# Down products of eight expert pairs in split form

### What is the reference?

```python
shared = jax.nn.silu(xf @ Ws_up) @ Ws_down
# cw: the weight of each token for each expert, zero outside its best 8
h = jax.nn.silu(jnp.einsum('td,edf->etf', xf, W_up))
y = jnp.einsum('etf,efd->etd', h, W_down)
routed = jnp.einsum('etd,te->td', y, cw)
g = silu(shared + routed)
```

### What does the change do?

The down products of pairs 10 to 17 become three products of high and low parts, as the up products are. The down weights of these pairs are split once, in the first sequence. For each such pair ScalarE copies `prod` into `ph` (float32r) one step after the weighting, VectorE subtracts `ph` from `prod` into `pl` two steps after it, and the products read `ph` and `pl`, rings of five. A slot of `prod` that held such a pair is free after the subtraction and no longer after the down product. Down products 4 and 5 move one step later, 6 one step earlier, 10 to 14 and 16 one step later.

```diff
-DEPTH = 7
+DEPTH, PARTS = 7, 5
+SPLIT_PAIRS = range(10, 18)
...
-        DOWN_SLOT = [2, 3, 4, 4, 5, 6, 8, 9, 11, 12, 12, 13, 15, 16, 16, 18, 19, 20, 20, 20, 24, 24, 24, 25, 26,
+        DOWN_SLOT = [2, 3, 4, 4, 6, 7, 7, 9, 11, 12, 13, 14, 16, 17, 17, 18, 20, 20, 20, 20, 24, 24, 24, 25, 26,
                      27, 30, 31, 31, 32, 33, 35, 35]
...
+        DOWN_SPLIT_AT = [9, 11]
...
+            def high(b, p):
+                k = p - SPLIT_PAIRS[0]
+                prod_ready.wait(act, b, p)
+                after_parts_use(act, b, k)
+                act.activation(ph[:, k % PARTS, :], prod[:, p % DEPTH, :], ACT.Copy).then_inc(high_ready.sem, 1)
...
                     if p:
                         activate(b, p)
+                    if p - 1 in SPLIT_PAIRS:
+                        high(b, p - 1)
...
+                yield DOWN_SPLIT_AT[0]
...
+                act.activation(dn_hi[:, :, :], dn[:, SPLIT_PAIRS[0]:SPLIT_PAIRS[0] + NS, :], ACT.Copy).then_inc(s_down_hi, 1)
...
+            def low(b, p):
+                k = p - SPLIT_PAIRS[0]
+                high_ready.wait(dve, b, k)
+                after_parts_use(dve, b, k)
+                dve.tensor_tensor(pl[:, k % PARTS, :], prod[:, p % DEPTH, :], ph[:, k % PARTS, :].bitcast(F32),
+                                  ALU.subtract).then_inc(low_ready.sem, 1)
...
                     if p:
                         weigh(b, p)
+                    if p - 2 in SPLIT_PAIRS:
+                        low(b, p - 2)
...
+                dve.tensor_tensor(dn_lo[:, :, :], dn[:, SPLIT_PAIRS[0]:SPLIT_PAIRS[0] + NS, :], dn_hi[:, :, :].bitcast(F32),
+                                  ALU.subtract).then_inc(s_down_lo, 1)
...
+                if p in SPLIT_PAIRS:
+                    k = p - SPLIT_PAIRS[0]
+                    low_ready.wait(pe, b, k)
+                    if b == 0 and k == 0:
+                        pe.wait_ge(s_down_lo, 1)
+                    mm3(bank[Y_BANK][:, :], dn_hi[:, k, :], dn_lo[:, k, :], ph[:, k % PARTS, :], pl[:, k % PARTS, :],
+                        start=False, stop=False).then_inc(down_done.sem, 1)
+                    return
```

More of the change, by code:

```diff
@@ L92, in build @@
         dn = sb("dn", [P, NP + 1, D])
+        NS = len(SPLIT_PAIRS)
+        dn_hi, dn_lo = sb("dn_hi", [P, NS, D], F32R), sb("dn_lo", [P, NS, D], F32R)
         wp_hi, wp_lo = sb("wp_hi", [P, w_proj.shape[1]], F32R), sb("wp_lo", [P, w_proj.shape[1]], F32R)
@@ L143, in build @@
         prod = sb("prod", [P, DEPTH, T])
+        ph, pl = sb("ph", [P, PARTS, T], F32R), sb("pl", [P, PARTS, T], F32R)
         gate_t = sb("gate_t", [P, T])
@@ L237, in build @@
         s_setup = sem("setup_made")
+        s_down_hi, s_down_lo = sem("down_high_parts_made"), sem("down_low_parts_made")
         s_passed = sem("lone_waits_passed")
@@ L275, in build @@
         prod_ready = signal("weighted_hidden_ready", NP)
+        high_ready, low_ready = signal("high_part_ready", NS), signal("low_part_ready", NS)
         down_done = signal("down_product_done", NQ)
@@ L336, in after_use, with after_parts_use @@
         def after_use(eng, b, p):
-            if p >= DEPTH:
-                down_done.wait(eng, b, p - DEPTH)
+            q = p - DEPTH if p >= DEPTH else max(q for q in range(NQ) if (q - p) % DEPTH == 0)
+            split = q in SPLIT_PAIRS
+            after(low_ready if split else down_done, eng, b if p >= DEPTH else b - 1,
+                  q - SPLIT_PAIRS[0] if split else q)
+        def after_parts_use(eng, b, k):
+            if k >= PARTS:
+                down_done.wait(eng, b, SPLIT_PAIRS[k - PARTS])
             else:
-                down_done.wait_previous(eng, b, max(q for q in range(NQ) if (q - p) % DEPTH == 0))
+                down_done.wait_previous(eng, b, SPLIT_PAIRS[max(m for m in range(NS) if (m - k) % PARTS == 0)])
         def first(b):
@@ L558, in _ @@
                       grown_ready, decay_ready, affexp_ready, cw_kept, ss_ready, ygt_ready,
-                      u_read, gate_ready):
+                      u_read, high_ready, gate_ready):
                 s.start(act)
@@ L711, in splits_left @@
                     split_high(n, SPLITS[n][0], SPLITS[n][1])
+                yield DOWN_SPLIT_AT[0]
+                for i in range(2):
+                    act.wait_ge(s_down[i], 16)
+                act.activation(dn_hi[:, :, :], dn[:, SPLIT_PAIRS[0]:SPLIT_PAIRS[0] + NS, :], ACT.Copy).then_inc(s_down_hi, 1)
             into = Mixer(merge(scan(0), enter(1), splits_left()))
@@ L729, in _ @@
                       top8_ready, replaced_ready, route_step, smask_ready, xdt_ready, yint_ready, y_ready,
-                      state_ready, s_kept, da_step, prod_ready,
+                      state_ready, s_kept, da_step, prod_ready, low_ready,
                       fin_step, fin_read):
@@ L977, in splits_left @@
                     split_low(dve, n)
+                yield DOWN_SPLIT_AT[1]
+                dve.wait_ge(s_down_hi, 1)
+                dve.tensor_tensor(dn_lo[:, :, :], dn[:, SPLIT_PAIRS[0]:SPLIT_PAIRS[0] + NS, :], dn_hi[:, :, :].bitcast(F32),
+                                  ALU.subtract).then_inc(s_down_lo, 1)
             into = Mixer(merge(scan(0), enter(1), splits_left()))
```

### Where does the old version spend its time?

One profiled execution on the slowest core, in us unless ns is written; L12 is line 12 of the kernel. 1 busy time (PEld: TensorE's weight loads), 2 busy tenths in 40 slices (PEclk: granted clock), 3 DMA queues, 4 the chain that ended last, 5 costly groups with the idle time before them and its releaser, 6 DMA issues.

```text
span 604.2 us, 8176 instructions
## 1 busy us (share of the span) xinstructions
PE 579.4 (96%) x2414; PEld 390.6 (65%) x2414; DVE 380.8 (63%) x927; ACT 298.3 (49%) x608; POOL 217.6 (36%) x278
## 2 busy tenths in 40 slices
PE   6789999999999999999999999999999999999996
PEld 5656676577665675667756667657766567566762
DVE  4956665774857748656666666577485775765542
ACT  3673373824647344643637337382464734464331
POOL 2424513363044431633324450336204443162320
PEclk9998999999999999999999999999999999999999
DMA  7444315434145322654235331543415532155210
GB/s 275 181 170 140 123 71 182 130 115 157 36 186 191 132 76 69 202 170 142 73 113 172 142 123 70 184 138 109 156 39 188 190 115 84 58 199 192 105 72 17
DMA packets 35116, 79.81 MB, mean 132 GB/s; under 512 B 3264, under 2 KB 17792, under 8 KB 34816
## 3 DMA queue, kind: packets, MB, share of 16 engines
q1 hardware_dynamic: 34416, 79.05, 37.6%
q10 hardware_dynamic: 656, 0.24, 0.2%
HBM read 76.13 MB, written 3.15 MB: 131 GB/s over the span
## 4 chain that ended last, share of the span: by engine, by line
PE 87%; ACT 4%; issue 4%; DVE 3%; DMA 2%; POOL 0%; POOLq 0%; SPq 0%; PEldq 0%; DVEq 0%
PE bank L1159 35%; PE bank L995 12%; PE bank L997 11%; PE bank L996 11%; PE bank L1101 5%; PE bank L1085 2%; PE bank L1105 2%; PE bank L1110 2%; ACT L673 2%; PE bank L1055 1%; PE bank L1069 1%; PE bank L1064 1%; PE bank L1056 1%; PE bank L1077 1%; DVE prod L938 1%
## 5 line engine op out<-in xcount | busy, mean ns | idle before, releaser
L1159 PE MATMUL bank<-prod,dn 128*128 128x512 f32 x528 | 258.3, 595 | 0.0
L938 DVE TENSOR_TENSOR prod<-bank,cwb 128x512 f32<-128x512 f32 x256 | 170.8, 682 | 100.7 <-ACT bank L673 79.9
L673 ACT ACTIVATE bank<-bank 128x512 f32<-128x512 f32 x256 | 142.0, 581 | 67.2 <-PE bank L997 66.7
L995 PE MATMUL bank<-xl,up_hi 128*128 128x512 f32 (+1 forms) x264 | 146.2, 554 | 9.8 <-DVE prod L938 9.8
L1159 PEld LDWEIGHTS bank<-prod,dn 128*128 128x128 f32 x528 | 98.0, 189 | 56.2 <-issue 41.3
L997 PE MATMUL bank<-xh,up_hi 128*128 128x512 f32 (+1 forms) x264 | 104.5, 396 | 0.0
L996 PE MATMUL bank<-xh,up_lo 128*128 128x512 f32 (+1 forms) x264 | 103.9, 394 | 0.0
L497 POOL TENSOR_TENSOR mix<-decay,smask 128x512 f32<-128x512 f32 x32 | 41.7, 1304 | 143.6 <-DVE smask L875 143.6
L485 POOL TENSOR_TENSOR spread_hi<-upper,da_hi 128x512 fp32r<-128x512 f32 x32 | 39.7, 1241 | 120.2 <-DVE da_lo L794 102.5
L995 PEld LDWEIGHTS bank<-xl,up_hi 128*128 128x128 f32 (+1 forms) x264 | 49.7, 188 | 44.2 <-issue 21.4
L996 PEld LDWEIGHTS bank<-xh,up_lo 128*128 128x128 f32 (+1 forms) x264 | 49.8, 189 | 22.5 <-issue 19.4
(11 more groups left out here) (129 smaller groups left out, 717.2 us busy)
## 6 DMA issues: line engine op xcount, KB each, us to landing
cwb<-cw_rows SPq DMA_DIRECT2D x128, 512.0 KB, 4.4
x_tok<-x SPq DMA_DIRECT2D x8, 256.0 KB, 2.8
dn<-w_down SPq DMA_DIRECT2D x2, 1024.0 KB, 12.2
x_res<-x SPq DMA_DIRECT2D x8, 256.0 KB, 2.8
out<-S SPq DMA_DIRECT2D x8, 256.0 KB, 4.5
landing<-w_up SPq DMA_DIRECT2D x3, 512.0 KB, 9.1
cw_rows<-cws SPq DMA_DIRECT2D x16, 64.0 KB, 2.1
prod<-w_up SPq DMA_DIRECT2D x1, 512.0 KB, 7.3
```

Source lines behind the costliest of these rows:

```text
L673: act.activation(hid[:, :], hid[:, :], ACT.Silu).then_inc(u_read.sem, 1)
L938: dve.tensor_tensor(prod[:, p % DEPTH, :], bank[U_BANK[p % len(U_BANK)]][:, :], cwb[:, i % BLOCKS, p % 2, :], ALU.mult)\
L995: pe.matmul(out_, lhs_hi, rhs_lo, start=start, stop=False)
L1159: pe.matmul(bank[Y_BANK][:, :], dn[0:n, p, :], prod[0:n, p % DEPTH, :], start=(p == 0), stop=(p == NP)).then_inc(down_done.sem, 1)
```

### How fast was the old version?

| what | value |
|---|---|
| median of three runs | 607.22 us (605.88 to 607.37) |
| the profiled execution's own time | 605.93 us |
| its span | 604.2 us |
| TensorE matmul busy | 579.4 us (96%), 2414 instructions |
| VectorE busy | 380.8 us (63%) |
| ScalarE busy | 298.3 us (49%) |
| chain that ended last, share of TensorE | 87% |
| granted TensorE clock, mean | 0.996 |
| down products (L1159) | 528 records, 258.3 us |

### What was predicted before the run?

TensorE was taken to bound the kernel where the change acts. From 607.2 us, 10.9 us saved, 4 us lost again in waits and 0.2 us added for splitting the weights gave 600.5 us, range 595.8 to 606.8 us.

### Did it help?

The edit saved 1.2% of the run time.

The changed kernel takes 599.56 us (median of four runs, 598.34 to 600.59) against 607.28 us for the kernel before in the same session: 0.9877 of it, with a 95% interval of 0.9854 to 0.9901. That is 7.7 us less. The profiled execution took 598.34 us, its span is 596.6 us.

A forecast was written before the change was run, and what follows sets the result against it.

The forecast's parts named there:

- The unit saving: On TensorE, a down product falls from 0.86 to 0.69 us; 64 x 0.17 = 10.9 us come off.
- What is given back: About 0.5 us per sequence, 4 us of the 10.9, lost as TensorE waits for next tokens or a weighting behind a subtraction.
- VectorE's room ahead of the dense stretch: VectorE, brought to 9.8 of 8 us in the steps of pairs 10 to 17, starts earlier, using 2.1 us idle before.
- the stretch of pairs 10 to 17: Steps where the change acts: TensorE has no idle time and bounds the kernel; VectorE is busy 7.1 of 8 us.
- The slower case: VectorE cannot shift work out; TensorE stands 1.8 us per sequence, 14.4 us less 10.9 saved: 610.7 us; slower, chance 0.10.

### Why was the prediction right on the time and wrong on the cause?

The main cause of the 7.7 us is the move of down products 4 to 6, a part of the change that the prediction put no price on. With that move alone, and all products in float32, the kernel took 599.4 us, 0.9869 of the kernel before (0.9837 to 0.9902); the changed kernel took 0.9877 (0.9854 to 0.9901). With the split alone and the three products back in their old steps it took 606.38 us, 0.9996 (0.9972 to 1.002). The move puts down product 6, which was ready, ahead of the up product of pair 11, which was not, and so fills a wait of about 1.1 us in each sequence and 2.0 us in the first. TensorE's wait for a weighting fell from 9.8 us in all to 0.6 us with that move alone. The net gain in the fifth sequence is 0.66 us (71.66 to 71.00 us), since TensorE then waits 0.43 us for an input from GpSimd that it did not wait for before.

*The unit saving.* The prediction took 0.86 us for a float32 down product and 0.69 us for a split one, 0.17 us less. That held: the trace after shows 0.86 and 0.69, and with the subtractions left out, which takes their load off VectorE, a sequence became 1.27 us shorter than with the same list of steps and no split, 0.16 us for each of eight products.

*What is given back.* The prediction said that about 0.5 us for each sequence, 4 us in all, is lost while TensorE waits for the next sequence's tokens or for a weighting. This is the step that failed, in size: the loss was about 1.3 us in a sequence, and by the run times nearly the whole saving. The place was right for the tokens. The subtractions cost 0.95 us in a sequence, and leaving them out made the kernel about 8 us faster (591.77 us). The later steps of down products 10 to 16 cost another 0.34 us, measured with nothing split, since they bring TensorE to the tokens sooner. Together that is 1.29 us against the 1.27 saved. Of sequences two to eight only the eighth, which has no next one to prepare, keeps a saving: 1.07 us with the split alone. No recurring wait for a weighting behind a subtraction came, but one that the prediction did not name did: the output scaling, late on VectorE, holds a PSUM bank that the scan's next output product writes (0.35 us in a sequence).

*VectorE's room ahead of the dense stretch.* The prediction counted 9.8 us of VectorE work for 8 us and hoped to begin it earlier, in the idle 2.1 us ahead. VectorE did use that time, and was then busy for 15.8 of 16 us. The idle time had room for nearly the total, but the work that TensorE waits for stood in the queue behind the subtractions.

*The wait that was on the page.* The page of before lists 9.8 us of TensorE idle at the first product of the up group, released by VectorE's weighting. It is 1.6% of the span, more than the 6.7 us of gain that was forecast, and the only wait of TensorE in that kernel that recurs in each sequence. The prediction read that TensorE has no idle time in the stretch of pairs 10 to 17, which is so, and did not ask which of the moved products lies beside the idle time elsewhere. The forecast of 600.5 us came near the measured 599.6 us by luck: the two misses, 4 us of loss in place of about 10 and nothing in place of about 7 us of gain, were nearly equal.

*The slower case.* It had TensorE stand still for 1.8 us in each sequence, 610.7 us in all. The waits behind VectorE were indeed what ate the split's saving, but at 1.29 us and not 1.8 us.

### What carries over to other kernels?

When a change touches a list of steps, price every entry of the list against the idle rows of the bottleneck engine: a ready product moved ahead of one that waits can be worth more than the arithmetic that the change is about. When work moves from the bottleneck engine to another, look not at that engine's share of the span but at what stands in its queue behind the new work, and which of it the bottleneck engine waits for. A time that comes out as forecast does not show that the reason was right; running each part of a change alone does.

### What did the runs show of the hardware that was not expected?

Waiting time can stand in a profile as busy time of a short matmul. The 32 token transposes are shown busy for 5.3 us in the kernel before, with 0.4 us of waiting beside them, for 7.4 us with all down products moved and nothing split, and for 9.5 us in the changed kernel, where the view of waits shows 2.7 us. The time from one start to the next gave the true cost, 1.28 us against 0.35 us for the four of the fifth sequence.

The copies on ScalarE took 627 ns each in the mean, against 582 ns for its activations in PSUM in the same kernel; they cost the kernel nothing that shows, since without the subtractions, but with the copies, the saving of the split came through.

The subtractions' mean of 782 ns hides two sizes. The 55 that did not run beside GpSimd's products `mix` and `xw` took 0.67 to 0.68 us each. The nine that did, the first of each sequence and one more in the eighth, took 1.18 to 1.48 us, and `xw` beside them took 1.07 to 1.09 us against about 0.62 us elsewhere. What this costs the kernel no run shows.
